# Cross-attention over 8192 keys: blocks of 256 keys with the whole maximum found a pair ahead, against chunks of 2048 with a running one

## The diff under test

A block is now 256 keys of both heads of a pair. The prologue is gone: the context is loaded, split and projected in 38 early cycles, and queries and outputs stay in SBUF. Key projections run 38 blocks and rough scores 35 blocks ahead of the scores, through a ring of 40 blocks of keys, so the maximum over all keys is known before a pair begins and nothing is rescaled. The two heads sit in partitions 0 to 63 and 64 to 127; scores and maxima are matmuls of 64 rows, one for each head in turn, into the two banks of a PSUM slot. The maximum row is a fourth score product. The 64-row matmuls of a block stand in two groups between the weighted sums, and the projections at the end of the cycle. Exponentials, copies and maxima take 1024 columns; the remainder of the probabilities is GpSimd's alone. The weighted sum has three matmuls of 65, 64 and 65 columns where it had two of 129 and 65.

```diff
-CHUNK = 2048
-NCHUNK = NKEY // CHUNK
-KB = CHUNK // P
-DUOS = KB // 2
-STEPS = 2 * DUOS
-KT = CHUNK // 512
+BLOCK = 256
+NBLOCK = NKEY // BLOCK
+BLOCKS = PAIRS * NBLOCK
+RAW_AHEAD = 2
+LOADS = 8
+K_AHEAD = 38
+M_AHEAD = 35
+K_RING = 40
+V_RING = 4
+S_SLOTS = 3
+P32_RING = 3
+P_RING = 4
...
+P_SHIFT = math.log(P_SCALE) / (M_UNIT * EXP_SCALE)
...
+        KH = sb("k_high", [P, K_RING * BLOCK], F16)
+        KL = sb("k_low", [P, K_RING * BLOCK], F16)
+        VT = sb("vt", [P, V_RING * 2, 2, VW], F16)
+        p32 = sb("p32", [P, P32_RING, 2 * T])
+        ph = sb("ph", [P, P_RING, 2 * T], F16)
+        pl = sb("pl", [P, P_RING * 2 * T], F16)
...
+        slot = [ctx.enter_context(nc.psum_tensor(f"slot{i}", [P, 2, 512], F32)) for i in range(S_SLOTS)]
+        O = ctx.enter_context(nc.psum_tensor("pv", [P, 2, 512], F32))
+        O_view = O[:, :, 0:QT * (DH + 1)].rearrange("p h (q n) -> p h q n", n=DH + 1)
...
+                for b in range(NBLOCK):
+                    pool.wait_ge(ctx_hi, b + 1)
+                    pool.wait_ge(ctx_up, b + 1)
+                    nc.gpsimd.tensor_tensor(C[:, b, 1], keep.ctx_raw[:, b + RAW_AHEAD], C[:, b, 0],
+                                            ALU.subtract).then_inc(ctx_lo, 1)
+                for k in range(2 * BLOCKS):
+                    pool.wait_ge(ph_ready, k + 1)
+                    nc.gpsimd.tensor_tensor(PL[:, k % P_RING], p32[:, k % P32_RING], ph[:, k % P_RING],
+                                            ALU.subtract).then_inc(pl_ready, 1)
...
+                def maxima(unit, W):
+
+                    p, b = at_pair(unit // 2)
+                    g, q = b // 2, 2 * (b % 2) + unit % 2
+                    for h, rows in halves():
+                        i = nc.tensor.matmul(W[:, h, :], Q[rows, p, 0, q * P:(q + 1) * P],
+                                             KH[rows, k_cols(p * NBLOCK + 2 * g, 2 * BLOCK)], start=True, stop=True)
...
+                def scores(c, n, W):
+
+                    p, _ = at_pair(c)
+                    at = k_cols(c).start + n * P
+                    cols = slice(at, at + P)
+                    for h, rows in halves():
+                        nc.tensor.matmul(W[:, h, :], KH[rows, cols], Q[rows, p, 0, :], start=True, stop=False)
+                    for h, rows in halves():
+                        nc.tensor.matmul(W[:, h, :], KL[rows, cols], Q[rows, p, 0, :], start=False, stop=False)
+                    for h, rows in halves():
+                        nc.tensor.matmul(W[:, h, :], KH[rows, cols], Q[rows, p, 1, :], start=False, stop=False)
+                    for h, rows in halves():
+                        i = nc.tensor.matmul(W[:, h, :], ONE[rows, :], MR[rows, p % 2, :], start=False, stop=True)
+                    i.then_inc(s_ready, 1)
+
...
+                def weigh(k):
...
+                    v = VT[:, k % (2 * V_RING)]
+                    for h in range(2):
+                        for q in range(QT):
+                            cols = slice(h * T + q * P, h * T + (q + 1) * P)
+                            nc.tensor.matmul(O_view[:, h, q, :], ph[:, k % P_RING, cols], v[:, h, 0:DH + 1],
+                                             start=(kb == 0 and q == 0), stop=False, skip_group_check=True)
+                            nc.tensor.matmul(O_view[:, h, q, 0:DH], ph[:, k % P_RING, cols], v[:, h, DH + 1:VW],
+                                             start=False, stop=False, skip_group_check=True)
+                            i = nc.tensor.matmul(O_view[:, h, q, :], PL[:, k % P_RING, cols], v[:, h, 0:DH + 1],
+                                                 start=False, stop=(kb == 2 * NBLOCK - 1), skip_group_check=True)
+                    i.then_inc(pv_done, 1)
+
...
+                def cycle(c):
+                    p, j = at_pair(c)
+                    if has_s(c):
+                        if j == 0:
+                            pe.wait_ge(mr_set, p + 1)
+                            pe.wait_ge(q_lo, p + 1)
+                        if has_m(c - 1):
+                            pe.wait_ge(m_red, 2 * (c - 1 + M_AHEAD) + 1)
+                        else:
+                            pe.wait_ge(v_done, c)
+                        if has_r(c - 1):
+                            pe.wait_ge(mr_set, p + 2)
+                        scores(c, 0, role(0, c))
+                    if has_m(c):
+                        pe.wait_ge(k_lo, min(c + K_AHEAD, BLOCKS))
+                        pe.wait_ge(v_done, c + 1)
+                        maxima(2 * (c + M_AHEAD), role(2, c))
+                    if c >= 2:
+                        weigh(2 * c - 3)
+                    if has_s(c):
+                        if has_m(c - 1):
+                            pe.wait_ge(m_red, 2 * (c - 1 + M_AHEAD) + 2)
+                        else:
+                            pe.wait_ge(exp_done, 2 * c - 1)
+                        scores(c, 1, role(1, c))
+                    if has_m(c):
+                        pe.wait_ge(exp_done, 2 * c + 1)
+                        maxima(2 * (c + M_AHEAD) + 1, role(0, c))
+                    if j != 1 and 1 <= c <= BLOCKS:
+                        weigh(2 * c - 2)
+                    if has_r(c):
+                        if has_m(c):
+                            pe.wait_ge(m_red, 2 * (c + M_AHEAD) + 1)
+                        else:
+                            pe.wait_ge(v_done, c + 1)
+                        max_row(p + 1, role(2, c))
+                    if has_k(c) or has_v(c):
+                        pe.wait_ge(exp_done, 2 * c + 2)
+                    if has_k(c):
+                        project_keys(c + K_AHEAD, role(1, c)[:, 0])
+                    if has_v(c):
+                        project_values(c + 1, role(1, c)[:, 1])
+                    if j == 1 and c <= BLOCKS:
+                        weigh(2 * c - 2)
...
+                def ctx_high(b):
+
+                    act.wait_ge(ctx_loaded[b % LOADS], 16 * (b // LOADS + 1))
+                    if b >= RAW_AHEAD:
+                        act.wait_ge(ctx_lo, b - RAW_AHEAD + 1)
+                    nc.scalar.activation(C[:, b, 0], keep.ctx_raw[:, b + RAW_AHEAD], ACT.Copy,
+                                         scale=CTX_SCALE).then_inc(ctx_hi, 1)
+                    act.wait_ge(ctx_hi, b + 1)
+                    nc.scalar.activation(keep.ctx_raw[:, b + RAW_AHEAD], keep.ctx_raw[:, b + RAW_AHEAD], ACT.Copy,
+                                         scale=CTX_SCALE).then_inc(ctx_up, 1)
...
+                def exp(k, W):
+                    act.wait_ge(s_ready, k + 1)
+                    if k >= P32_RING:
+                        act.wait_ge(pl_ready, k - P32_RING + 1)
+                    nc.scalar.activation(p32[:, k % P32_RING], W[:].rearrange("p h n -> p (h n)"), ACT.Exp,
+                                         scale=EXP_SCALE).then_inc(exp_done, 1)
+
+                def probabilities_high(k):
+                    act.wait_ge(exp_done, k + 1)
+                    if k >= P_RING:
+                        act.wait_ge(pv_done, k - P_RING + 1)
+                    nc.scalar.activation(ph[:, k % P_RING], p32[:, k % P32_RING], ACT.Copy).then_inc(ph_ready, 1)
+
+                def cycle(c):
+                    exp(2 * c, role(0, c))
+                    if c >= 1:
+                        probabilities_high(2 * c - 1)
+                    exp(2 * c + 1, role(1, c))
+                    probabilities_high(2 * c)
+                    if has_k(c):
+                        keys_high(c + K_AHEAD, role(1, c)[:, 0])
+                    weights_high(c)
...
+                def early_cycle(c):
+                    g = c + K_AHEAD
+                    if has_m(c):
+                        for n in range(2):
+                            reduce_maxima(2 * (c + M_AHEAD) + n, role(2 + n, c))
+                    keys_low(g, O[:, early_bank(g, 0)])
+                    if g in Q_AFTER:
+                        if Q_AFTER[g] == 0:
+                            for d in range(DT):
+                                dve.wait_ge(turned, d + 1)
+                                nc.vector.tensor_copy(xnT[:, d, :], slot[d // 2][:, d % 2, :]).then_inc(turned_out, 1)
+                        queries_low(Q_AFTER[g], O[:, early_bank(g, 1)])
+                    row_and_weights(c)
+
...
+                def values(g, W):
+
+                    at = g % V_RING * 2
+                    v = VT[:, at:at + 2].rearrange("p k h n -> p (k h) n")
+                    W = W[:, 0:BLOCK].rearrange("p (k n) -> p k n", n=DH)
+                    dve.wait_ge(v_filled, g + 1)
+                    if g >= V_RING:
+                        dve.wait_ge(pv_done, 2 * (g - V_RING) + 2)
+                    nc.vector.tensor_scalar(v[:, :, 0:DH], W, KV_EVAC, None, ALU.mult).then_inc(v_hi, 1)
+                    dve.wait_ge(v_hi, g + 1)
+                    nc.vector.scalar_tensor_tensor(out=v[:, :, DH + 1:VW], in0=W, scalar=KV_EVAC, in1=v[:, :, 0:DH],
```

(174 more changed lines are left out.)

661 lines of the change are left out of this document (148 added, 513 removed).

## The computation

```python
x = x + xattn(layernorm(x), ctx)     # 512 queries, 8192 keys of width 384, 16 heads of 64
x = x + attn(layernorm(x))           # causal, 16 heads of 32
x = x + moe(layernorm(x))            # 8 experts, the best 2 of each row

def xattn(x, context, Wq, Wk, Wv, Wo, bo):
    q, k, v = x @ Wq, context @ Wk, context @ Wv      # split into 16 heads of 64
    sim = einsum('bhid,bhjd->bhij', q, k) * 64 ** -0.5
    out = einsum('bhij,bhjd->bhid', softmax(sim), v)
    return out @ Wo + bo
```

## Baseline

| What | Value |
|---|---|
| Time, median of 3 | 2238.4 us (2238.0 to 2242.64) |
| Profiled execution, its own time | 2240.55 us |
| Its span | 2238.8 us |
| TensorE busy | 2004.3 us, 90% |
| VectorE busy | 1819.9 us, 81% |
| ScalarE busy | 1711.2 us, 76% |
| GpSimd busy | 1071.4 us, 48% |
| Mean granted TensorE clock | 0.958 |

### Its profile

One profiled execution on the slowest core, in us unless ns is written; L12 is line 12 of the kernel. 1 busy time (PEld: TensorE's weight loads), 2 busy tenths in 40 slices (PEclk: granted clock), 3 DMA queues, 4 the chain that ended last, 5 costly groups with the idle time before them and its releaser, 6 DMA issues. The chain is left out here.

```text
span 2238.8 us, 51744 instructions
## 1 busy us (share of the span) xinstructions
PE 2004.3 (90%) x20412; PEld 1354.0 (60%) x20412; DVE 1819.9 (81%) x3366; ACT 1711.2 (76%) x2690; POOL 1071.4 (48%) x1071
## 2 busy tenths in 40 slices
PE   6599889988998899889988998899889978777999
PEld 2366666666666676667666666667667644354444
DVE  6699889988998899889988998899889943575543
ACT  5388888888988888889888888888888871583442
POOL 0356556655665566556655665565555660020000
PEclk9899999999999999999999999999999999897999
DMA  8000000000000000000000000000000050003320
GB/s 314 25 6 2 2 2 18 2 1 10 10 2 1 18 2 2 1 18 1 2 1 18 2 2 2 18 2 2 2 6 2 2 191 3 17 2 105 112 84 19
DMA packets 30349, 57.70 MB, mean 26 GB/s; under 512 B 2968, under 2 KB 6168, under 8 KB 30112
## 3 DMA queue, kind: packets, MB, share of 16 engines
q1 hardware_dynamic: 28960, 52.35, 6.7%
q10 hardware_dynamic: 1152, 2.10, 0.2%
HBM read 48.15 MB, written 5.24 MB: 24 GB/s over the span
## 5 line engine op out<-in xcount | busy, mean ns | idle before, releaser
L435 POOL TENSOR_TENSOR pl<-p,ph 128x512 f16<-128x512 f32 x512 | 687.2, 1342 | 581.0 <-ACT ph L684 567.6
L662 ACT ACTIVATE p<-scores,ln_p 128x512 f32<-128x512 f32 x1024 | 694.4, 680 | 43.5 <-PE scores L544 28.9
L755 DVE TENSOR_REDUCE cmx<-work 128x1 f32<-128x512 f32 x1011 | 653.7, 682 | 7.9
L684 ACT ACTIVATE ph<-p 128x1024 f16<-128x1024 f32 x512 | 540.9, 1056 | 41.9 <-ACT p L662 0.7
L564 PE MATMUL pv<-vt,ph 128*128 128x129 f16 x4096 | 499.1, 222 | 6.0 <-POOL pl L435 2.8
L769 DVE TENSOR_TENSOR pl<-p,ph 128x512 f16<-128x512 f32 x512 | 442.9, 865 | 40.7 <-ACT ph L684 24.4
L566 PE MATMUL pv<-vt,pl 128*128 128x65 f16 x4096 | 471.1, 194 | 0.0
L566 PEld LDWEIGHTS pv<-vt,pl 128*128 128x128 f16 x4096 | 371.4, 98 | 119.6 <-issue 6.3
L564 PEld LDWEIGHTS pv<-vt,ph 128*128 128x128 f16 x4096 | 382.6, 98 | 81.2 <-DVE acc L792 9.8
L457 POOL TENSOR_TENSOR sb<-sa,ones 64x256 f16<-64x256 f16 x512 | 339.2, 662 | 134.4 <-issue 38.5
L542 PE MATMUL scores<-qa,sa 128*128 128x512 f16 x1024 | 393.6, 384 | 3.7 <-ACT p L662 2.0
(11 more groups left out here) (189 smaller groups left out, 1689.5 us busy)
## 6 DMA issues: line engine op xcount, KB each, us to landing
ctx_raw<-in_ctxT SPq DMA_DIRECT2D x16, 768.0 KB, 7.1
store<-in_L_ffn_w_in SPq DMA_DIRECT2D x8, 1024.0 KB, 7.3
store<-in_L_ffn_w_out SPq DMA_DIRECT2D x8, 1024.0 KB, 5.5
wq<-in_L_xattn_Wq SPq DMA_DIRECT2D x1, 2048.0 KB, 10.5
q_by_pair<-qout ACTq DMA_DIRECT2D x8, 256.0 KB, 4.1
q_raw<-q_by_pair SPq DMA_DIRECT2D x8, 256.0 KB, 3.5
o_by_pair<-out SPq DMA_DIRECT2D x8, 256.0 KB, 2.0
store<-in_L_xattn_Wo SPq DMA_DIRECT2D x1, 2048.0 KB, 8.6
```

The source lines that it names most:

```text
L435: nc.gpsimd.tensor_tensor(pl[:, d % RING, cols], p32[:, d % 2, cols], ph[:, d % RING, cols], ALU.subtract).then_inc(pl_pool, 1)
L662: nc.scalar.activation(p32[:, d % 2, b * T:(b + 1) * T], bank[:], ACT.Exp, bias=ln_p[:], scale=EXP_SCALE).then_inc(exp_done, 1)
L684: nc.scalar.activation(ph[:, d % RING, :], p32[:, d % 2, :], ACT.Copy).then_inc(ph_ready, 1)
L755: nc.vector.tensor_reduce(cmx[:, h, q, kt:kt + 1], W[:], X_AXIS, ALU.max).then_inc(job_free, count_of(job))
```

## A guess before measuring

TensorE was taken to bound the kernel before, a 6.4 us chain across engines the changed one: fill 135 + full blocks 1395 + last blocks 209 + pair ends 10 + behind the loop 400 = about 2150 us, range 2060 to 2240.

## Timing with the edit

Change in run time: -1.7%.

The changed kernel takes 2200.6 us (2197.27 to 2203.34), the kernel before 2239.02 us: a ratio of 0.9825, 95% interval 0.9807 to 0.9843. The prediction said 2150 us.

A forecast was written before the change was run, and what follows sets the result against it.

The forecast's parts named there:

- the last 38 blocks: Loop end, no keys or maxima ahead: blocks end on GpSimd at 5.5 us each, 209 us.
- the fill: Ahead of the loop: 38 blocks of projection, maxima and splitting on VectorE, 135 us with first loads against 104.
- the ring that was to set a block's pace: Full block: first scores 1.0, exponential 1.05, copy 1.06, second exponential 1.05, projections 1.9, handovers 0.3: 6.4 us.
- the mean of 6.85 us: Loop before: 6.85 us per 256 keys of a pair, 5.9 us of it TensorE work, the rest waits.
- 5.5 us of work: TensorE work per 256 keys after: scores stay 1.7, maxima halve to 0.4, weighted sums grow to about 1.5.
- Two 64-row matmuls share the array: TensorE scores and maxima: two 64-row matmuls should share the array; scores stay at 1.7 us, maxima halve to 0.4.
- the way to slower: 64-row pairs do not overlap: ten more 0.21 us per block, 7.75 us, about 2450 us; slower given 0.14.
- Full blocks: Loop over keys: 218 full blocks at the 6.4 us chain take 1395 us.
- pair ends: Ends of the pairs in the loop: cost 10 us.
- Behind the loop: After the loop: 406 us shrink to about 400, as the round trip through memory goes.

## Looking back

### Why the prediction was right on the side and wrong on the size

**The main cause.** The change gained 38 us, not 88, because its plain blocks became slower than what they replaced: 6.56 us for 256 keys where two plain steps before took 6.0. One wait on TensorE makes 0.28 us of that: with it moved off the path the blocks took 6.28 us and the kernel 2135.1. What it won, it won in the steps that were longer than plain ones (a step is 256 keys of one head): there the kernel before lost some 26 us a pair of heads (218.4 us less 64 plain steps of 3.0), half of it in the two steps of 9.7 us in which new queries are split, and the changed one 4 (213.8 less 32 times 6.56). The difference of 4.7 us a pair, eight times, is 37 us. The loop over keys fell by more, from 1727 to 1649 us; the other 41 us come from its end, where the last 38 blocks have no key projections and maxima left to do, and the fill ahead of the loop pays them back with 40. The long steps alone are worth more than the whole gain: the kernel before without splitting new queries from the second pair on (the old ones used on, so that this work is left out) took 2180.1 us, 20 less than the change.

**The step that failed** is the one on the ring that was to set a block's pace: first scores, exponential, copy, second exponential, projections, with 0.3 us of handovers, 6.4 us. The trace shows that this ring does set the pace, but that its link from the copy to the second exponential holds a wait that the sum left out: ScalarE idles 0.34 us in each block for the second scores. These stand behind a chain on TensorE and VectorE. The first maxima wait for the remainder of the values, which VectorE makes only after the projections end: 0.26 us. Each change between 64-row and 128-row matmuls shows about 0.1 us. With the first maxima moved behind the weighted sum, and nothing else, blocks took 6.28 us and the kernel 2135.1 us: this one wait cost 65 us, more than the 50 by which the forecast was missed. With all 64-row work in one group, so that the second scores stand right behind the first and ScalarE's idle time between the two exponentials is gone, it was 6.11 us and 2101.5 us. The ring without its wait was thus some 0.3 us shorter than the 6.4 forecast, and by luck this covered part of what was missing.

**The reading behind it.** I took the mean of 6.85 us for the pace of every block, 5.9 us of TensorE work and the rest waits. The work was right, but a plain pair of steps ran at 6.0 us, all but without waits; the waits lay in the longer steps, half of them in two steps of 9.7 us a pair, and behind these two lay a lower granted clock (0.97 on the mean of 200 to 1760 us, against 1.00 in 200 to 1590 us after). A mean over a loop with rare long stalls does not give its plain step. Had I listed the steps, the question would have been whether 5.5 us of work could be packed as tightly as 5.9 had been.

**What held.** Two 64-row matmuls share the array. When both halves of the scores came from the same 64 rows (one head left out), the kernel took 2571.6 us and not 2200.6; when the maxima alone were made so that they could not share, 2255.2 us with blocks of 6.75 us, slower than before. The range held the time, and the side was right. The price of the way to slower was added up wrongly, as ten more matmuls of 0.21 us on 5.5 us make 7.6 us and not 7.75; nothing hung on it.

**The other terms.** Full blocks with their pair starts took 1454 us (144.8 to about 1598) against 1395 and 10, 49 more, of which the longer block is 218 times 0.16, 35. The other 14 are blocks above the plain length, 24 us in all where the forecast had 10 for pair ends: 13 blocks in which weights are split took 8.11 us, 20 us of the 24. The fill ended at 144.8 us against 135. The last 38 blocks took 5.14 us each, 195 us against 209. GpSimd was to end them and did not: it idled 0.9 us in each for ScalarE's copy, because it needed 2.13 us for 1024 columns, not the 2.65 drawn from 1.33 us for 512, which was the mean of executions of about 1.16 and up to 1.68 us. Behind the loop nothing was gained, 406 us against 400. Together 51 us, the miss.

### What to carry to other kernels

Before pricing a block by the mean of its loop, list the starts of one instruction and look at the differences: a loop can be packed in its plain steps and lose half of its waiting time in two steps of 64. When matmuls are merged and reordered, follow each wait from the last producer to the next matmul that stands behind it in program order; here a matmul that waited 0.26 us in the middle of a chain delayed all that followed. A ring that is added up from its instructions must also hold what stands ahead of each input on the other engine. Work of one row count in one group was the fastest order tried here.

### What the runs showed of the hardware that was not expected

**Matmuls on different rows overtake each other.** With four score matmuls of one head in front of four of the other in program order, the trace starts them in pairs 0.22 us apart, and the time stays within 13 us of the paired order (2213.3 against 2200.6 us), while the same eight on equal rows cost 371 us more. The Trainium skill, in "TensorE: Matmul & The Clock Gate", section "The mechanism", holds that matmuls start and end in strict program order; these traces show starts out of it, and the measurement decides.

**Changing the row count shows about 0.1 us.** In the kernel after, from the last 64-row matmul to the first 128-row one it is 0.32 us instead of 0.21, and in the other direction 0.12 where 0.03 is the rate of the 65-column matmuls ahead. Why was not tried, and no run changes it alone.

**GpSimd and VectorE hold each other up.** In the kernel before, both subtract remainders of 512 columns. GpSimd takes 1158 ns at the median and up to 1677, VectorE 693 and up to 1674. In the 192 cases in which VectorE's began first and the two overlapped by over 0.1 us, GpSimd's took over 1.25 us; in the 179 in which GpSimd's began first it never did, and in 143 of these VectorE's took over 0.85 us. In the kernel after, GpSimd subtracts alone and takes 2130 ns for 1024 columns, 1065 for 512, each time within 10 ns. The engines of the same kernel around the splitting of weights (timeline, not every row):

```profile
868.13 2.13 POOL L294 TENSOR_TENSOR pl<-p,ph 128x1024 f16<-128x1024 f32 x1 [0.17 <-ACT ph L536]
...
869.19 1.49 DVE L563 SCALAR_TENSOR_TENSOR w_hl<-w_raw,w_hl 128x384 f16<-128x384 f32 x1 [1.66 <-ACT w_hl L484]
...
870.60 0.41 DVE L577 SCALAR_TENSOR_TENSOR k_low<-slot,k_high 128x256 f16<-128x256 f32 x1
...
871.95 0.39 PE L337 MATMUL slot<-k_high,queries_then_o 64*128 64x512 f16 x2 [1.66 <-DVE vt L597]
```

VectorE's 384 columns take 1.49 us, 0.56 in the kernel before, and end 0.4 us after GpSimd's subtraction ends at 870.26; that block takes 8.11 us instead of 6.56, twice in most pairs. The Trainium skill, in "SBUF — State Buffer", section "Who interferes with whom", states that a VectorE instruction with two inputs from SBUF and a GpSimd one that reads SBUF exclude each other; these rows agree. No run here takes one of the two away.
